# The unit vectors of a graph layer's edges kept in SBUF and not in a PSUM bank

## What was changed

The tile of the unit vectors is allocated in SBUF, in the same shape and type, and still under the name `unit_ps`. The instruction that writes it and the two that read it are the same, as are all waits.

```diff
         row_ps = ps("row_ps")
         win_ps = ps("win_ps")
         upd_ps = ps("upd_ps")
-        unit_ps = ps("unit_ps", (P, 2, 3, V))
+        unit_ps = sb("unit_ps", [P, 2, 3, V])
```

## What the kernel has to compute

```python
rhat = edge_vec / (jnp.linalg.norm(edge_vec, axis=-1, keepdims=True) + 1e-12)
Y1 = SQ3 * rhat
...
w = (h @ mlp_w2 + mlp_b2).reshape(-1, 4, MUL)          # MLP of the edge's radial embedding, MUL = 32
...
ss = xs[senders]                                       # gathered rows of projected nodes
vv = xv[senders]
m0 = w[:, 0] * ss
m1 = w[:, 1][:, :, None] * ss[:, :, None] * Y1[:, None, :]
m2 = w[:, 2][:, :, None] * vv
m3 = w[:, 3] * (jnp.einsum('emc,ec->em', vv, Y1) / SQ3)
...
msg_s = jax.ops.segment_sum(mid_s, receivers, num_segments=num_nodes)
msg_v = jax.ops.segment_sum(mid_v, receivers, num_segments=num_nodes)
...
x = _layernorm(x + out)
```

## Baseline

| | |
|---|---|
| time, median of 3 (lowest to highest) | 3984.49 us (3983.49 to 3984.84) |
| the profiled execution: time / span | 3978.5 us / 3976.7 us |
| PE busy | 3076.0 us (77%) |
| DVE (VectorE) busy | 2664.5 us (67%) |
| ACT (ScalarE) busy | 1225.0 us (31%) |
| POOL (GpSimd) busy | 2954.9 us (74%) |
| granted TensorE clock, mean | 0.912 |

### Profiler output for the unedited kernel

The page is one execution under the profiler, slowest core; times in us unless marked ns, Lnnn a source line. Parts: engine busy times, 40 slices in busy tenths (PEclk is TensorE's granted clock), DMA queues, the critical chain, the costliest instruction groups (busy, mean ns, idle before and its releaser), DMA issues. The chain is left out here.

```text
span 3976.7 us, 61948 instructions
## 1 busy us (share of the span) xinstructions
PE 3076.0 (77%) x15386; PEld 1989.8 (50%) x15386; DVE 2664.5 (67%) x7399; ACT 1225.0 (31%) x2031; POOL 2954.9 (74%) x3141
## 2 busy tenths in 40 slices
PE   6878777777777887777777777777787777777776
PEld 5555444444545555554445544555555445554444
DVE  5766666666666666666666666666666666666666
ACT  3323333332333232333333333333233323233332
POOL 3777777777777777777777777777777777777776
PEclk8998999999999889889999999998988999998998
DMA  7222222222222222222222222222222222222222
GB/s 223 60 59 59 57 59 63 62 63 63 62 62 63 63 62 63 63 61 63 63 62 63 63 61 62 63 63 62 63 63 61 63 63 63 63 62 62 62 63 55
DMA packets 244264, 262.14 MB, mean 66 GB/s; under 512 B 103845, under 2 KB 194106, under 8 KB 244106
## 3 DMA queue, kind: packets, MB, share of 16 engines
q0 software_dynamic: 100000, 205.00, 18.9%
q1 hardware_dynamic: 131320, 50.39, 4.9%
q10 hardware_dynamic: 12914, 6.40, 0.6%
HBM read 241.29 MB, written 26.61 MB: 67 GB/s over the span
## 5 line engine op out<-in xcount | busy, mean ns | idle before, releaser
L539 POOL DMA_INDIRECT rows<-projected,idx x3125 | 2950.3, 944 | 986.3 <-issue 951.2
L1117 DVE TENSOR_TENSOR dot<-rows,unit_ps 128x384 f32<-128x384 f32 x782 | 432.6, 553 | 1200.1 <-DMA rows<-projected,idx 1199.7
L872 ACT ACTIVATE h<-hid_ps,bias 128x448 f32<-128x448 f32 x896 | 567.4, 633 | 1919.8 <-PE hid_ps L647 1170.0
L660 PE MATMUL w_ps<-b_rows,ones_bf 128*128 128x512 bf16 x782 | 320.7, 410 | 864.6 <-DVE msg L1131 847.0
L680 PE MATMUL win_ps<-msg,one_hot 128*64 128x256 f32 x6250 | 937.9, 425 | 0.2 <-DVE msg L1131 0.2
L664 PE MATMUL w_ps<-w_diag,h 128*128 128x256 f32 x3128 | 916.3, 421 | 0.0
L664 PEld LDWEIGHTS w_ps<-w_diag,h 128*128 128x128 f32 x3128 | 659.8, 211 | 82.8 <-issue 0.3
L660 PEld LDWEIGHTS w_ps<-b_rows,ones_bf 128*128 128x128 bf16 x782 | 75.5, 97 | 1213.5 <-DVE msg L1131 799.5
L680 PEld LDWEIGHTS win_ps<-msg,one_hot 128*64 128x64 f32 x6250 | 410.9, 147 | 521.7 <-issue 419.5
L1125 DVE TENSOR_REDUCE dot_sum<-dot 128x128 f32<-128x384 f32 x782 | 455.6, 583 | 0.0
L1123 DVE TENSOR_TENSOR msg<-w_ps,rows 128x384 f32<-128x384 f32 x782 | 428.3, 548 | 0.0
(11 more groups left out here) (115 smaller groups left out, 1988.9 us busy)
## 6 DMA issues: line engine op xcount, KB each, us to landing
rows<-projected,idx POOLq DMA_INDIRECT x3125, 2.5
old_sum<-node_sum SPq DMA_DIRECT2D x112, 64.0 KB
node_sum<-new_sum SPq DMA_DIRECT2D x112, 64.0 KB
ln_in<-node_sum SPq DMA_DIRECT2D x98, 64.0 KB, 1.8
node_sum<-in_x SPq DMA_DIRECT2D x1, 6250.0 KB, 22.7
out_nodes<-ln_out SPq DMA_DIRECT2D x97, 64.0 KB
x_ring<-in_x ACTq DMA_DIRECT2D x24, 256.0 KB, 4.1
projected<-proj SPq DMA_DIRECT2D x24, 256.0 KB, 4.2
```

The lines of the kernel that those rows point to most:

```text
L539: pool.indirect_dma_start(rows[b][g][:, v - g * GT, :], None, table[:, :], bass.IndirectOffsetOnAxis(ap=idx[b][:, v:v + 1], axis=0))\
L660: nc.tensor.matmul(bank[:, :], ones_bf[:, :], b2_rows[:, :, :].rearrange("p a f -> p (a f)"), start=True, stop=False)
L872: nc.scalar.activation(to[:, i * HCOL:(i + 1) * HCOL], hid_ps[n % 2][:, 0:HCOL], ACT.Silu, bias=bias01[:, layer:layer + 1]).then_inc(hid_c ...
L1117: nc.vector.tensor_tensor(dot[i][:, :, :, :], xv, spread(y, 3, MUL), ALU.mult).then_inc(msg_step, 1)
```

## Timing with the edit

The edit hardly moved the run time (+0.45%).

The kernel takes 4002.0 us (median of 4 runs, 4000.07 to 4003.45) where the one before takes 3983.99 us (median of 4, 3983.32 to 3984.84): a ratio of 1.0045, with a 95% interval of 1.003 to 1.006. It is slower by 18 us. The profiled execution took 4000.07 us, with a span of 3998.3 us, 21.6 us more than the 3976.7 us before.

What follows compares the result with a forecast made beforehand. GpSimd's 3125 serial gathers were taken to set the pace: 2950.3 + 951.2 = 3901.5 of 3976.7 us. VectorE's changes vanish in its idle 1200 us, under 1 us behind the last gather, giving 3984 us; predicted 3985 us, 3972 to 4080.

Steps and rivals of the forecast that it cites:

- its likeliest case: Whole kernel: the same time as before, predicted at 3985 us, chance 0.55.
- The change of the products' own durations: VectorE's two products reading the unit vectors (553 and 544 ns, 782 times each): tens of nanoseconds either way on each.
- the small write of the unit vectors: On VectorE: said to have no operand in PSUM after the change, like the two products reading the vectors.
- rival for slower: VectorE's two-SBUF-input products disturb GpSimd's gather issue: 429 us on top, about 4413 us; slower 0.37, mostly at smaller prices.
- the sum: Whole kernel: 3984 us plus or minus the spread, with VectorE's changes absorbed in its idle 1200 us.
- two sums with both inputs in SBUF: Trace before, 2012.80 us: they lie over a gather's start, it still took 0.95 us; taken as evidence against a large price.

## Looking back

### Why the prediction was right in its range, and only by luck in its likeliest case

The kernel became slower by 18 us, from 3983.99 to 4002.0 us. The main cause: a VectorE product that takes both of its inputs from SBUF, begins some 0.05 us or more before a gather of GpSimd, and still runs 0.13 us after the gather's start, holds that gather until the product ends. Each gather held is time lost, since the gathers run end to end and set the kernel's time. With the unit vectors in PSUM no product of the group has two inputs in SBUF; with them in SBUF two have. In the trace after the change, 46 of 3125 gathers were held, for 14.9 us in all, of the 20.3 us by which the gathers became longer. With the same two products moved onto the gathers' starts, by another order and a small extra product, the kernel took 4197.84 us, 217 us over the kernel before; the same order and extra product with the vectors in PSUM cost 2 us, not clear of the noise (ratio 1.0006, 0.9995 to 1.0016).

Right: that GpSimd's gathers set the time, 1.25 us each, end to end. The 20.3 us more of gathers is nearly the whole of the 21.6 us of the span; VectorE's own 12 us on the dot product vanished in its 1200 us of waiting for rows. The change of the products' own durations was put at tens of nanoseconds either way; it was 15 ns on the dot product and 1 ns on the other. One reading was wrong, and nothing hung on it: the small write of the unit vectors was said to have no operand in PSUM any more, but it still reads `row_ps`, which lies there.

Right by luck: the prediction gave 0.55 to the same time, and a ratio of 1.0045 is within the 2% that count as the same. But it came there by the way that the prediction held less likely, that two tensors read from SBUF disturb the gathers' issue, as its rival for slower (0.37). That the price stayed under 2% is a matter of where the products fall, which the prediction did not work out; nearly the same instructions cost 217 us elsewhere. Its time of 3985 us, in which the gathers stayed as they were, was 17 us short of 4002.0 us.

Mis-sized: the sum put the lengthening of the gathers at nothing, and it measured 20.3 us; the rival was priced as if each of the two products held a gather by half its length, 429 us. In fact 43 dot products of 782 held one, by 0.33 us in the mean, and the block product almost never, since it starts mostly over 0.5 us into a gather and is over before the next. With only the block product reading SBUF the kernel took 3981.48 us (ratio 1.0001, 0.9991 to 1.001); with only the dot product 4003.81 us (1.0061, 1.0044 to 1.0078). The smallness is a matter of place. A gather's rows land a median 2.5 us after its issue in the trace before, two periods of 1.25 us, and the dot product starts when they land: so it starts near the start of another gather, mostly a little too late to hold it. Where it starts 0.04 to 0.30 us ahead, gathers of the trace after take 1222 to 1248 ns in the mean; from there on, 945 to 947 ns.

The step that failed: the prediction took as evidence against a large price of the rival that two sums with both inputs in SBUF lay over the start of a gather, at 2012.80 us, and that it still took 0.95 us; it added that they cover only its first 0.3 us. The first of them ended at 2012.90 us, 0.10 us after the gather's start and so before the point at 0.13 us, and the second began at 2012.93 us, just after it. The pair straddled the one point that counts. An example in which two things overlap shows that they don't collide only if it covers all of the time in which they could.

The trace before the change already held cases for the rival. Once a chunk, VectorE compares a tensor in SBUF with a column of numbers in SBUF (L1101):

```profile
938.76 0.28 DVE L1101 TENSOR_SCALAR place<-iota_f,window_node 128x128 f32<-128x128 f32 x1
938.85 1.01 POOL L539 DMA_INDIRECT rows<-projected,idx  x1 [0.30 <-issue]
```

This comparison ends 0.19 us after the gather's start, and the gather takes 1.01 us. Of the 112 comparisons, 19 began 88 to 140 ns ahead of a gather and ended over 0.13 us after its start: all 19 gathers are longer, by 9 to 66 ns, and the comparison's end, counted from the gather's start, less that extra time is 125 to 133 ns, the same point.

The Trainium skill, "SBUF — State Buffer", section "SBUF: two separate sides", says that a VectorE op with two SBUF inputs and a GpSimd op that reads SBUF exclude each other, and that whichever starts first has the shared ports for its whole instruction. On VectorE's side the traces agree: the gather waits for the product's end. On GpSimd's side they do not: a gather of 944 ns stretches a product by some 80 ns at most (0.63 us for 0.55), and a product that starts 0.06 us or more into a gather runs within 4 ns of its usual time in the mean. That the gather reads its row numbers from SBUF at that early point fits all runs, but no run moved that read, so it is argued and not shown.

Open: the rest of the change's 20.3 us, some 5 us, is mostly 1 to 2 ns on most of the gathers (median 945 for 944). In the run with only the block product in SBUF the profiled execution had 946 ns and took 3987.59 us, 6 us over that kernel's own median; in the run with only the dot product the median was 944 ns. With both products reading SBUF in another order it was 944 ns as well. So it does not follow from where the vectors lie, and what sets it is not known.

### What to carry to other kernels

Where GpSimd issues gathers end to end, look at what VectorE has running at the start of each: a product of two SBUF tensors that starts just ahead of a gather holds it until the product ends, and one operand in PSUM, as the unit vectors were before, avoids it. The number of such products says little about the price; where they fall against the gathers does, and here that ranged from nothing measurable to 217 us for nearly the same instructions. So a small loss can become a large one through a reordering that costs nothing by itself, and it is safer to take the second SBUF input away than to rely on the phase.

### What the runs showed of the hardware that was not expected

The window is narrow and the same in all runs: the product's end less the gather's extra time was 125 to 128 ns in the mean, over 5 to 669 held gathers of each of the five kernels in which a product read SBUF twice. The winner is decided within some 20 ns: in the trace after, a dot product that starts 60 to 40 ns ahead of the gather held it in 24 of 30 cases, and one that starts 40 to 0 ns ahead in 1 of 142, and then ran 607 ns in the mean in place of 554. That line moves a little from kernel to kernel: with the products moved onto the gathers' starts, block products that began 40 to 31 ns ahead held the gather in 51 of 52 cases. A sum over one SBUF tensor (the reduction of the dot product, 128x384, 583 ns) that lay over the same point in the trace before, started 40 to 300 ns ahead of a gather, left all 18 such gathers at 943 ns in the mean. Nor are two SBUF tensors needed for a hold: the comparison of one SBUF tensor with a column in SBUF, in the trace before, held all 19 gathers that it lay over from 88 ns or more ahead. The 25 comparisons that began 86 to 23 ns ahead left the gather at 940 to 947 ns and ended 256 to 260 ns after its start, up to 346 ns long in place of 280. What sets this comparison apart from the reduction was not tested.
